# Own share and bias on GpSimd, normalising on ScalarE, and the two best experts by two maxima

**Profile.** The page is one execution under the profiler, slowest core; times in us unless marked ns, Lnnn a source line. Parts: engine busy times, 40 slices in busy tenths (PEclk is TensorE's granted clock), DMA queues, the critical chain, the costliest instruction groups (busy, mean ns, idle before and its releaser), DMA issues.

```text
span 1988.3 us, 26837 instructions
## 1 busy us (share of the span) xinstructions
PE 1500.5 (75%) x7684; PEld 993.5 (50%) x7685; DVE 1003.2 (50%) x1976; ACT 586.9 (30%) x1318; POOL 673.6 (34%) x809
## 2 busy tenths in 40 slices
PE   2479999999998699993256666666669774799952
PEld 1434444566665466672133333333335663699952
DVE  4799999555134643433234444444447397222214
ACT  0476666100000223331023333323235260233210
POOL 5100000233333000115756666666664200422244
PEclk8689999999999699995567777877779775899976
DMA  8100000000200100002323333333330013566644
GB/s 263 49 0 0 0 0 0 1 1 6 65 9 1 62 1 12 23 23 79 108 79 91 89 93 93 93 93 93 93 88 20 22 43 108 169 214 212 208 142 141
DMA packets 93700, 143.65 MB, mean 72 GB/s; under 512 B 14412, under 2 KB 61419, under 8 KB 93460
## 3 DMA queue, kind: packets, MB, share of 16 engines
q0 software_dynamic: 26432, 70.50, 12.8%
q1 hardware_dynamic: 51308, 42.19, 6.6%
q10 hardware_dynamic: 15848, 29.56, 4.5%
HBM read 116.56 MB, written 25.64 MB: 72 GB/s over the span
## 4 chain that ended last, share of the span: by engine, by line
PE 62%; another core or an unknown queue 11%; DVE 10%; issue 8%; ACT 4%; POOL 2%; DMA 2%; ACTq 1%; SPq 0%; DVEq 0%; POOLq 0%
PE ps L1172 11%; PE ps L1318 10%; PE ps L1113 8%; PE ps L1436 5%; PE ps L1450 5%; PE ps L1224 4%; PE ps L1238 4%; PE ps L1117 3%; PE ps L1323 3%; ACT mem L946 3%; POOL mem L750 2%; PE ps L1257 1%; PE ps L1363 1%; PE ps L1140 1%
## 5 line engine op out<-in xcount | busy, mean ns | idle before, releaser
L750 POOL DMA_INDIRECT mem<-table,mem x391 | 372.1, 952 | 203.1 <-issue 101.4
L1318 PE MATMUL ps<-mem 128*128 x832 | 327.3, 491 | 6.1 <-issue 1.7
L1323 PE MATMUL ps<-mem 128*128 128x264 bf16 x416 | 136.2, 327 | 174.3 <-ACT mem L946 95.6
L946 ACT ACTIVATE mem<-ps x416 | 162.1, 390 | 347.8 <-PE ps L1318 141.2
L719 POOL TENSOR_SCALAR mem<-mem 128x128 f32<-128x128 f32 x156 | 105.1, 688 | 469.1 <-ACT mem L865 304.2
L1172 PE MATMUL ps<-mem 128*128 128x384 bf16 x1300 | 226.3, 330 | 4.3 <-DMA mem<-L_gnn_b_dram 3.5
L1113 PE MATMUL ps<-mem 128*128 128x400 bf16 x816 | 207.7, 336 | 28.9 <-DVE mem L1620 13.2
L1620 DVE TENSOR_TENSOR mem<-mem 128x1600 bf16<-128x1600 f16 x204 | 203.6, 998 | 0.0
L863 ACT ACTIVATE mem<-ps x204 | 170.8, 837 | 82.9 <-PE ps L1113 76.2
L1318 PEld LDWEIGHTS ps<-mem 128*128 128x128 f32 x832 | 156.8, 234 | 76.6 <-issue 59.8
L1323 PEld LDWEIGHTS ps<-mem 128*128 128x128 bf16 x416 | 45.3, 109 | 254.5 <-issue 239.6
(11 more groups left out here) (436 smaller groups left out, 2049.6 us busy)
## 6 DMA issues: line engine op xcount, KB each, us to landing
mem<-L_ffn_W_dram ACTq DMA_DIRECT2D x56, 512.0 KB
ys<-mem SPq DMA_DIRECT2D x1, 7168.0 KB
ys<-mem SPq DMA_DIRECT2D x56, 128.0 KB
mem<-table,mem POOLq DMA_INDIRECT x395
mem<-x_dram SPq DMA_DIRECT2D x8, 640.0 KB, 8.1
mem<-L_ffn_W_dram SPq DMA_DIRECT2D x4, 1024.0 KB, 6.9
table<-mem SPq DMA_DIRECT2D x6, 528.0 KB
xn_d<-mem SPq DMA_DIRECT2D x6, 512.0 KB, 3.1
```

The source lines that it names most:

```text
L750: pool.indirect_dma_start(ring[:, t % RING, :], None, table3[:, :], bass.IndirectOffsetOnAxis(ap=IDX[:, t:t + 1], axis=0)).then_inc(row_in ...
L946: act.activation(Uf[:, bass.ds(to, ROW)], flat[:, bass.ds(bank, ROW)], ACT.Copy).then_inc(st_out, 1)
L1318: pe.matmul(flat[:, bass.ds(bank, ROW)], OH[:, q % 2, s, :], ringW[:, bass.ds(slot, ROW)], start=False, stop=False, skip_group_check=True) ...
L1323: pe.matmul(flat[:, bass.ds(clear, ROW)], zeroG[:, 0:P], zeroG[:, :], start=True, stop=False, skip_group_check=True)
```

**Old kernel.**

| | us |
|---|---|
| median of 3 runs | 1984.73 |
| lowest and highest run | 1984.24, 1994.57 |
| the profiled execution | 1990.14 |
| its span, first to last instruction | 1988.3 |
| TensorE busy in the span | 1500.5 (75%) |
| VectorE busy | 1003.2 (50%) |
| ScalarE busy | 586.9 (30%) |
| GpSimd busy | 673.6 (34%) |

**Task.**

```python
# layer 3: attention with 4 heads of 64, over the edges and each node's loop to itself
h = layernorm(x) @ W                       # 3125 x 256
alpha = exp(leaky_relu(a_src[s] + a_dst[d]) - max over the edges into d)
alpha = alpha / (sum over the edges into d + 1e-16)
x = x + relu(sum over edges of h[s] * alpha, bias added)
# layer 4: of 8 experts the two with the greatest probability
xf = layernorm(x)
probs = softmax(xf @ gate_w + gate_b)
top2_vals, top2_idx = top_k(probs, 2)      # of equal ones the lower index first
out = sum over the two: top2_val * (gelu(xf @ w1 + b1) @ w2 + b2)
x = x + out
```

**Patch.** Four things change. The own share and, for chunks 1 to 6, the bias move to GpSimd, as one product and one add per chunk; blocks 0 and 1 stay with ScalarE as eight small products, and chunk 0's bias stays with VectorE. Normalising moves from VectorE to ScalarE, as scale and bias of one activation per block; VectorE computes `shift`, minus the mean by the reciprocal root, in `shifts(c)`, which for chunk c - 1 stands behind the first product of join(c). The two best experts are found by a maximum, the lowest index among equals (by `early`, which falls from 8 to 1), then the same again with the first lowered by 4. Two small constants are computed ahead of the gate product's wait, and the exponential of the softmax uses other semaphores. The core of the diff, the declarations left out:

```diff
@@ GpSimd, behind the comparisons for the join @@
+            pool.wait_ge(share_ready, 1)
+            for c in range(len(CH)):
+                bs = slice(C0[c] + (2 if c == 0 else 0), C0[c] + CH[c])
+                n = bs.stop - bs.start
+                rows = HN[:, bs, :]
+                heads = rows.rearrange("p b (h c) -> p b h c", c=HC)
+                pool.tensor_tensor(heads, heads, E12[:, 1, bs, :].unsqueeze(3).broadcast_to([P, n, HEADS, HC]), ALU.mult).then_inc(own_scaled, 1)
+                if c:
+                    pool.wait_ge(own_scaled, c + 1)
+                    pool.tensor_tensor(rows, rows, biasbc[:, :].unsqueeze(1).broadcast_to([P, n, D]), ALU.add).then_inc(self_done, 1)
@@ ScalarE @@
             act.wait_ge(share_ready, 1)
-            own_rows(0)
-            own_rows(1)
+            for b in range(2):
+                for h in range(HEADS):
+                    hs = slice(h * HC, (h + 1) * HC)
+                    ins = act.activation(HN[:, b, hs], HN[:, b, hs], ACT.Copy, scale=E12[:, 1, b, h:h + 1])
+            ins.then_inc(self_out, 1)
             for c in range(len(CH) + 1):
...
-                if c + 2 < len(CH):
-                    own_rows(c + 2)
                 if c:
                     act.wait_ge(tr3_ready, c)
...
+                if c < len(CH):
+                    act.wait_ge(shift_ready, c + 1)
+                    for b in range(C0[c], C0[c] + CH[c]):
+                        ins = act.activation(XN[:, b, :], X[:, b, :], ACT.Identity, bias=shift[:, b:b + 1], scale=rstd[:, b:b + 1])
+                    ins.then_inc(ln3_ready, 1)
@@ VectorE @@
+            def shifts(c):
+                bs = slice(C0[c], C0[c] + CH[c])
+                dve.wait_ge(std3_ready, c + 1)
+                ch.link(dve.reciprocal(rstd[:, bs], rstd[:, bs]))
+                dve.scalar_tensor_tensor(shift[:, bs], mv[:, bs, 0], -1.0, rstd[:, bs], ALU.mult, ALU.mult).then_inc(shift_ready, 1)
+
             def join(c):
...
+                if c:
+                    shifts(c - 1)
+                else:
+                    dve.wait_ge(own_scaled, 1)
                 dve.wait_ge(acc_taken, c + 1)
-                dve.wait_ge(self_done, c + 1)
+                if c:
+                    dve.wait_ge(self_done, c)
+                else:
+                    dve.wait_ge(self_out, 2)
                 ch.link(dve.tensor_tensor(hg, hg, ta, ALU.add))
-                ch.link(dve.tensor_tensor(hg, hg, biasbc[:, :].unsqueeze(1).broadcast_to([P, n, D]), ALU.add))
+                if c == 0:
+                    ch.link(dve.tensor_tensor(hg, hg, biasbc[:, :].unsqueeze(1).broadcast_to([P, n, D]), ALU.add))
...
             for c in range(len(CH)):
                 join(c)
-                if c:
-                    normal(c - 1)
-            normal(len(CH) - 1)
+            shifts(len(CH) - 1)
...
-            others = CW[:, :, :].unsqueeze(2).broadcast_to([P, NB, NE, NE])
-            own = CW[:, :, :].unsqueeze(3).broadcast_to([P, NB, NE, NE])
-            ch.mark(dve.tensor_tensor(GT, others, own, ALU.is_gt))
-            ch.link(dve.tensor_tensor(EQ, others, own, ALU.is_equal))
-            ch.link(dve.tensor_tensor(EQ, EQ, LOW[:, :, :].unsqueeze(1).broadcast_to([P, NB, NE, NE]), ALU.mult))
-            ch.link(dve.tensor_tensor(GT, GT, EQ, ALU.add))
-            ch.link(dve.tensor_reduce(RK, GT, AX.X, ALU.add))
-            ch.mark(dve.tensor_scalar(valid, iotaP[:, :], float(TAIL), None, ALU.is_lt))
-            ch.link(dve.tensor_scalar(RK, RK, 2.0, None, ALU.is_lt))
+            def best(of, chosen):
+                ch.link(dve.tensor_reduce(rstd[:, :], of, AX.X, ALU.max))
+                ch.link(dve.tensor_tensor(chosen, of, rstd[:, :].unsqueeze(2).broadcast_to([P, NB, NE]), ALU.is_equal))
+                ch.link(dve.tensor_tensor(chosen, chosen, early.unsqueeze(1).broadcast_to([P, NB, NE]), ALU.mult))
+                ch.link(dve.tensor_reduce(rstd[:, :], chosen, AX.X, ALU.max))
+                ch.link(dve.tensor_tensor(chosen, chosen, rstd[:, :].unsqueeze(2).broadcast_to([P, NB, NE]), ALU.is_equal))
+
+            best(CW[:, :, :], RK)
+            ch.link(dve.scalar_tensor_tensor(SLOTM, RK, -4.0, CW[:, :, :], ALU.mult, ALU.add))
+            best(SLOTM, SLOT)
+            ch.link(dve.tensor_tensor(RK, RK, SLOT, ALU.add))
```

More of the change, by code:

```diff
@@ L281, in build @@
         DEN = sb("DEN", [P, NB, HEADS])
+        shift = sb("shift", [P, NB])
         assert place[0] <= ringAt + 8192
@@ L337, in build @@
         b1r32 = sb("b1r32", [NE * FC, P])
-        LOW = sb("LOW", [P, NE, NE])
         CW = sb("CW", [P, NB, NE])
@@ L367, in build @@
         valid = over(1)
+        early = TEF[:, 0:NE]
         PAIR = 2 * NB
@@ L439, in build @@
         gate_ps = sem("gate_ps")
-        gmax_ready = sem("gmax_ready")
-        gexp_ready = sem("gexp_ready")
         b1t_ps = sem("b1t_ps")
@@ L513, in build @@
         self_done = sem("self_done")
+        own_scaled = sem("own_scaled")
+        shift_ready = sem("shift_ready")
         acc_taken = sem("acc_taken")
@@ L723, in _ @@
             pool.wait_ge(o_ps, NB)
-            pool.memset(LOW[:, :, :], 1.0).then_inc(consts, 1)
             pool.memset(TRI[:, :], 1.0).then_inc(consts, 1)
@@ L727, in _ @@
             pool.memset(keep[:, :, :], 1.0).then_inc(consts, 1)
-            pool.wait_ge(consts, CONSTS + 4)
-            pool.affine_select(out=LOW[:, :, :], in_=LOW[:, :, :], compare_op=ALU.is_gt, fill=0.0, base=0,
-                               pattern=[[1, NE], [-1, NE]], channel_multiplier=0).then_inc(consts, 1)
+            pool.wait_ge(consts, CONSTS + 3)
             pool.memset(keep[:, :, 0:1], 0.0).then_inc(consts, 1)
@@ L733, in _ @@
                                pattern=[[1, P]], channel_multiplier=-1).then_inc(consts, 1)
-            pool.wait_ge(consts, CONSTS + 7)
+            pool.wait_ge(consts, CONSTS + 5)
             pool.wait_ge(ad_clear, 32)
@@ L978, in _ @@
             act.activation(E12[:, :, :, :], E12[:, :, :, :], ACT.Exp).then_inc(self_out, 1)
[L980 to L985, removed]
-            act.wait_ge(share_ready, 1)
-            own_rows(0)
-            own_rows(1)
+            act.wait_ge(share_ready, 1)
+            for b in range(2):
[3 more added lines that the diff above has]
+            ins.then_inc(self_out, 1)
             for c in range(len(CH) + 1):
@@ L1000, in _ @@
                         act.activation(XT[:, k, C0[c - 1] * P:(C0[c - 1] + CH[c - 1]) * P], ps[:, 4 + k, 0:CH[c - 1] * P], ACT.Copy).then_inc(xt3_ready, 1)
-            act.wait_ge(gmax_ready, 1)
-            act.activation(CW[:, :, :], CW[:, :, :], ACT.Exp).then_inc(gexp_ready, 1)
+                if c < len(CH):
[3 more added lines that the diff above has]
+                    ins.then_inc(ln3_ready, 1)
+            act.wait_ge(exp_in, 4)
+            act.activation(CW[:, :, :], CW[:, :, :], ACT.Exp).then_inc(exp_out, 1)
             act.wait_ge(b1t_ps, 1)
@@ L1987, in join @@
                 ins.then_inc(var3_ready, 1)
[L1989 to L1998, removed]
             for m in range(len(CH)):
@@ L2004, in _ @@
                 join(c)
-                if c:
-                    normal(c - 1)
-            normal(len(CH) - 1)
+            shifts(len(CH) - 1)
             dve.wait_ge(ln3_ready, len(CH))
             ch.mark(dve.tensor_copy(iotaF, iotaC[:, :]))
+            ch.mark(dve.tensor_scalar(valid, iotaP[:, :], float(TAIL), None, ALU.is_lt))
+            ch.mark(dve.tensor_scalar(early, iotaC[:, 0:NE], -1.0, float(NE), ALU.mult, ALU.add))
             ch.mark(dve.tensor_copy(rowB.rearrange("p (b s) -> p b s", s=2), iotaC[:, 0:NB].unsqueeze(2).broadcast_to([P, NB, 2])))
@@ L2013, in _ @@
             ch.link(dve.tensor_reduce(rstd[:, :], CW[:, :, :], AX.X, ALU.max))
-            dve.tensor_tensor(CW[:, :, :], CW[:, :, :], rstd[:, :].unsqueeze(2).broadcast_to([P, NB, NE]), ALU.subtract).then_inc(gmax_ready, 1)
-            dve.wait_ge(gexp_ready, 1)
+            dve.tensor_tensor(CW[:, :, :], CW[:, :, :], rstd[:, :].unsqueeze(2).broadcast_to([P, NB, NE]), ALU.subtract).then_inc(exp_in, 1)
+            dve.wait_ge(exp_out, 4)
             ch.link(dve.tensor_reduce(rstd[:, :], CW[:, :, :], AX.X, ALU.add))
```

**Predicted.** Bound: VectorE's join and normalising, TensorE's tail, then VectorE's routing. Gains of 2.9 us at the first turn, 4.4 over four chunks and 4.7 in routing make 12.0, from the median 1984.73 to 1973 us; range 1962 to 1990.

**After the run.** Change in run time: -0.5%.

The changed kernel takes 1977.04 us (median, 1974.21 to 1984.64) against 1985.31 us (1981.56 to 1994.67) of the kernel before in the same measurement; the ratio is 0.995 [0.9935, 0.9965]. The forecast was 1973 us, 12.0 us less; by the ratio the change is worth about 10 us (7 to 13), by the medians 8.3.

What follows compares the result with a forecast made beforehand.

Steps and rivals of the forecast that it cites:

- Routing: Choice of the two best experts: twelve short linked VectorE instructions, 4.8 us instead of 9.53; gain 4.7 us.
- The collision: Join: VectorE and GpSimd (POOL) two-tensor instructions exclude each other, GpSimd seldom slipping in; 2 us charged to the first chunk.
- TensorE's chunk: Join loop: TensorE's turn, gate and join set the pace at 7.15 us a chunk, between 6.3 and 8.0.
- TensorE's idle before the turns: Sign that the forecast is right: in the join loop, TensorE's waits ahead of its turns nearly vanish.
- GpSimd: Join work moved to GpSimd (POOL): 13 instructions, 2.1 us per 1024 elements, range 1.5 to 2.7.
- no bound: Rival, 17%: GpSimd (POOL) bounds the join, at 4.8 us an instruction and 12.3 a chunk; 1996 us.
- ScalarE: Normalising four blocks on ScalarE takes 1.72 us; with copies and root some 3.1 us per chunk, under VectorE's 5.9.
- table load in the loop: Rival, 6%: ScalarE's root and identity share no table, so loads in the join loop lose 7.6 us; 1980 us.
- Tail: From the turn of chunk 4 to the gate product, TensorE's stretch at clock 0.50 stays 14.8 us.
- leave it no pause: Tail: chunk 5's shift and normalising run beside TensorE's preceding turn and gate, so TensorE doesn't wait.
- alternation: Rival, 18%: in the join GpSimd (POOL) takes its turn at every gap; 6.4 us gained with routing, 1978 us.

Runs made afterwards that it cites:

- join only: The changed kernel with the old all-pairs routing put back; ratio 0.998 to the kernel before.
- busy TensorE: The changed kernel with eight useless 128x256 products on TensorE ahead of the turn of chunk 5; ratio 0.9938 to the kernel before.
- split last: The changed kernel with the last two of chunk 5's four blocks normalised by VectorE; ratio 0.9964 to the kernel before.
- the memsets: The changed kernel with every GpSimd product and add replaced by a memset of the same region; gate product 50.99 us after the shares, whole time not compared.
- short GpSimd instructions: The changed kernel with GpSimd's products and adds cut to a few columns, as many instructions; gate product 50.44 us after the shares, whole time not compared.
- paced kernel: The changed kernel with chunk 1's own share on ScalarE and GpSimd's later steps waiting for each chunk's max-addition; ratio 0.9918 to the kernel before.
- paced, split and busy kernel: The paced kernel with two of chunk 5's blocks normalised by VectorE and useless TensorE products in the last two pauses; ratio 0.99 to the kernel before.

**Why the prediction was right, and where it wasn't.**

- **Routing.** Right: the first instruction to the mask takes 12.27 - 7.55 = 4.72 us less, predicted 4.7, and the kernel with the routing alone shows it by itself.
- **The collision.** This step failed. "Whether POOL slips into these no row shows. I take it that it seldom does": it slips in each time. It is queued and ready, so it goes when VectorE's instruction ends, and VectorE at GpSimd's next end. The charge was 2 us up to the first turn; it is 4.5 (3.9 in chunk 0 and 0.6 on the first shift), and that is the 2.5 us by which this turn stands later than forecast (17.94 us after the shares, against 1609.0 - 1593.59 = 15.4). GpSimd's queue sets this turn: in four executions with its work as in the changed kernel (after, join only, busy TensorE, split last) VectorE's first product started between 1.87 and 2.93 us after the shares, and the turn at 17.94 or 17.95; an earlier start only lengthens the first wait (in the busy kernel VectorE's first add took 2.94 us, not 1.90). In all the waits are 8.3, and without them the gate product came 8.7 us earlier. The Trainium skill ("SBUF — State Buffer", Who interferes with whom) has it that a VectorE instruction with two inputs in SBUF contends with a GpSimd one that reads SBUF, not with one that only writes. By that rule the memsets should cost nothing and the sums and products up to a whole instruction; the runs agree, with 1.23 beside the memsets and up to 2.92 beside GpSimd's products and adds.
- **TensorE's chunk.** This step failed too: VectorE's chunk, 6.9 us at the worst, was to stay below TensorE's 7.15, which then sets the pace. From the first turn to that of chunk 4 VectorE set it. While GpSimd had work, VectorE's chunks took 7.84 and 7.82 us (1602.31, 1610.15, 1617.97), its own 5.65 and 2.2 of waits; after that 5.65 and 6.05. TensorE's idle before the turns wasn't nearly gone: 1.09 us at chunk 1 and 1.00 at chunk 2, for ScalarE behind VectorE. TensorE's own full set takes 6.1 us at full clock, as the short GpSimd instructions show; 7.15 was the middle of two sets of the earlier trace rows, one partly at 0.50. The forecast also counted four full sets, where the fourth joins only one block.
- **The sum of these.** Four chunks gained 4 x (8.25 - 6.77) = 5.9 us instead of 4.4, the first turn 0.4 instead of 2.9, and the turn of chunk 4 came 6.3 us earlier, predicted 7.3. That two errors, 2.5 us too much and 1.5 too little, nearly cancel is luck.
- **GpSimd.** 1.90 and 2.00 us alone, predicted 2.1. It was no bound: it was done within chunk 2, and the first turn wasn't later than before.
- **ScalarE.** Four blocks take 2.07 us, not 1.72: 0.35 us later at the first turn. In this execution VectorE's first product stood 0.27 us nearer to the shares than before (2.93, 3.20), so the two nearly cancel in the account above. No table load in the loop; that rival is out.
- **Tail.** 14.82 us before, 14.92 after, predicted the same, but only two thirds of it for the reason given. From the turn of chunk 5 on it is 9.79 and 9.80 us, at a clock of 0.50 as predicted. The 5.03 and 5.12 us ahead of that are equal by luck. Before, the turn of chunk 4 and its gate product filled them at 0.50. After, TensorE was busy for 2.78 us of them, the turn at 1.09 instead of 1.97, and then waited 2.34 us for ScalarE, which copies chunk 4 before it normalises chunk 5. So the step that shift and normalising "leave it no pause" was wrong: a wait took the place of the slow clock.
- **The rivals.** The mechanism of the alternation is what happens; its price was too high. It had GpSimd done 32 us after the shares and all of VectorE's chunk 3 behind that; GpSimd was done after 28.8, while VectorE made chunk 2's statistics, which the rival had put behind it. So chunk 3 started 29.35 us after the shares instead of 34.4, and that is its miss: from there to the turn of chunk 4 it had 15.2 us, and the kernel took 15.7. It said 6.4 us where the stages show 10.9. The measured 1977 lies nearer to its 1978 than to my 1973, but not by its sum.
- **The rest.** From the shares to the mask it is 10.9 us of the 12.0. In the profiled executions the stretch from the mask to the end is 2.6 us longer; over the kernels that leave nothing out it took 316 to 323 us, with 316.3 of the kernel before the shortest. TensorE's longest waits there stand ahead of an expert tile's first product (23.55 and 14.61 us, 19.28 before), where the code has it wait for that tile's weights; the profile names no releaser. Whether something is given back there or the one profile of before was lucky wasn't tried.

**What to carry to other kernels.**

Work moved to GpSimd beside a VectorE that sums two tensors in memory isn't hidden: they take turns, instruction by instruction. Place it by a wait where VectorE reads one tensor or PSUM (here behind the max-addition, with chunk 1's product on ScalarE), and it costs 0.7 us a chunk instead of 2.2 to 3.9. Before a tail of dependent small TensorE work is counted as fixed, look at its granted clock: here, by the stages of one execution each, 4.4 us of it were bought with products that compute nothing.

**What the runs showed that I had not expected.**

- The pause in front of a turn doesn't by itself tell what clock follows. Behind 1.43 us the turn of chunk 4 took 1.09 us in the paced kernel and 1.97 in the busy one; the same turn stood at 1.09 in the paced, split and busy kernel, with the pause filled. In the kernel with the routing alone the turn of chunk 3 took 1.09 behind 1.91 us. What decides it stays open; with the last two pauses filled it stood at 1.00 in both executions.
- Even a four-element VectorE instruction waits for GpSimd when it reads two tensors: the product for shift took 0.66 to 0.87 us instead of 0.16, while the reciprocal ahead of it, with one input, kept its 0.17.
